# In a norm over nodes, GpSimd adds the shift, and VectorE takes the row of scales from PSUM

## The diff under test

VectorE writes the row of scales to PSUM bank 6 and not to SBUF, and does only the five multiplies by it. GpSimd does the five adds of beta, each behind the multiply of its part (semaphore `scaled`), and ScalarE's tanh waits for GpSimd's add (`shifted`). SyncE's load of the next rows into `rowv` waits for the five adds of GpSimd.

```diff
@@ SyncE
-            sp.wait_ge(bn_go, 3 + 2 * PARTS_N)
+            sp.wait_ge(shifted, PARTS_N)
             for e in range(NE):
                 sp.dma_start(rowv[:, e, :], A["L0_ffn_b2"][e].partition_broadcast(P)).then_inc(biases_in, 16)
@@ GpSimd
+            for n in range(PARTS_N):
+                ag = AG[:, PART * n:PART * n + PART, :]
+                gp.wait_ge(scaled, n + 1)
+                gp.tensor_tensor(ag, ag, rowv[:, 3, :].unsqueeze(1).to_broadcast([P, PART, D]), ALU.add).then_inc(shifted, 1)
             gp.wait_ge(begins_ready, 1)
@@ ScalarE
             for n, ag, sq in parts:
-                act.wait_ge(bn_go, 3 + PARTS_N + n + 1)
+                act.wait_ge(shifted, n + 1)
                 act.activation(ag, ag, ACT.Tanh).then_inc(act_bn, 1)
@@ VectorE
             v(ve.reciprocal(stat[:, 1, :], stat[:, 1, :]))
-            v(tt(stat[:, 1, :], stat[:, 1, :], rowv[:, 2, :], ALU.mult))
+            v(tt(B[6][:, 0:D], stat[:, 1, :], rowv[:, 2, :], ALU.mult))
             for n, ag, x1 in parts:
-                v(tt(ag, ag, wide(stat[:, 1, :]), ALU.mult))
-                tt(ag, ag, wide(rowv[:, 3, :]), ALU.add).then_inc(bn_go, 1)
+                tt(ag, ag, wide(B[6][:, 0:D]), ALU.mult).then_inc(scaled, 1)
```

More of the change, by code:

```diff
@@ L324, in build @@
         (consts, padded, x_in, src_padded, src_in, dst_in, weight_in, recs_filled, edges2_in, recs_zeroed, bd_zeroed, weights_in, signs,
-         vec_step, stats_ready, root_ready, cnt_ready, pre_ready, pos1_ready, wxt_ready, wxt_out, wc_ready,
+         scaled, shifted, vec_step, stats_ready, root_ready, cnt_ready, pre_ready, pos1_ready, wxt_ready, wxt_out, wc_ready,
          wc_out, hh_ready, xr_ready, tp_done, t_out, proj_done, proj_out, sup_ready, mlp_in, ag_zeroed,
@@ L334, in build @@
                 "consts padded x_in src_padded src_in dst_in weight_in recs_filled edges2_in recs_zeroed bd_zeroed weights_in signs "
-                "vec_step stats_ready root_ready cnt_ready pre_ready pos1_ready wxt_ready wxt_out wc_ready "
+                "scaled shifted vec_step stats_ready root_ready cnt_ready pre_ready pos1_ready wxt_ready wxt_out wc_ready "
                 "wc_out hh_ready xr_ready tp_done t_out proj_done proj_out sup_ready mlp_in ag_zeroed "
```

## The program it belongs to

```python
support = x @ _hamilton(weight)
msgs = edge_weight[:, None] * support[edge_col]
agg = jax.ops.segment_sum(msgs, edge_row, num_segments=n)
mean = jnp.mean(agg, axis=0)
var = jnp.mean(jnp.square(agg - mean), axis=0)
y = (agg - mean) * jax.lax.rsqrt(var + BN_EPS) * gamma + beta
return jnp.tanh(y)
...
x = x + _L0_gnn_ref(xn, ...) + _L0_mix_ref(xn[None], ...)[0]
x = x + _L0_ffn_ref(_layernorm(x, axis=-1)[None], ...)[0]
```

## Where the time went without the edit

| | before |
|---|---|
| median of 3 runs | 1680.53 us (1679.24 to 1683.08) |
| the profiled execution: time, span | 1680.78 us, 1678.9 us |
| busy in the span: TensorE / VectorE / ScalarE / GpSimd | 74% / 68% / 29% / 67% |
| granted TensorE clock, mean | 0.888 |

### Profiler output for the unedited kernel

One profiled execution on the slowest core, in us unless ns is written; L12 is line 12 of the kernel. 1 busy time (PEld: TensorE's weight loads), 2 busy tenths in 40 slices (PEclk: granted clock), 3 DMA queues, 4 the chain that ended last, 5 costly groups with the idle time before them and its releaser, 6 DMA issues. The chain is left out here.

```text
span 1678.9 us, 19164 instructions
## 1 busy us (share of the span) xinstructions
PE 1246.3 (74%) x4652; PEld 776.3 (46%) x4652; DVE 1148.9 (68%) x3562; ACT 486.8 (29%) x958; POOL 1121.7 (67%) x1166
## 2 busy tenths in 40 slices
PE   0007884699999788777677878884699999999505
PEld 0005741255556444444334444563656676666404
DVE  7985446788899689999789999857611323234347
ACT  0003521222221444444434444324321222222212
POOL 2777777777777677777777777750577777777500
PEclk9999965799999779999879999857599999999757
DMA  5001210000000233333333333373012121221542
GB/s 159 8 2 27 64 50 2 2 2 3 3 2 2 79 104 104 104 106 104 105 103 103 105 105 105 106 76 107 12 36 61 47 62 48 62 62 34 153 122 77
DMA packets 98457, 109.84 MB, mean 65 GB/s; under 512 B 41634, under 2 KB 81724, under 8 KB 98364
## 3 DMA queue, kind: packets, MB, share of 16 engines
q0 software_dynamic: 43520, 62.08, 15.8%
q1 hardware_dynamic: 41708, 42.01, 7.7%
q10 hardware_dynamic: 13136, 4.69, 1.1%
HBM read 85.66 MB, written 23.03 MB: 65 GB/s over the span
## 5 line engine op out<-in xcount | busy, mean ns | idle before, releaser
L545 POOL DMA_INDIRECT RT<-table,POSI x440 | 423.5, 962 | 139.5 <-PE bank L904 80.1
L533 POOL DMA_INDIRECT recs<-RS,POSI x392 | 390.1, 995 | 156.0 <-issue 123.7
L904 PE MATMUL bank<-RT 128*128 128x256 f32 x880 | 326.0, 460 | 105.7 <-ACT RT L664 50.8
L664 ACT ACTIVATE RT<-RR,RS 128x128 f32<-128x128 f16 x440 | 229.5, 525 | 328.4 <-PE bank L904 325.1
L559 POOL DMA_INDIRECT RR<-table,SRCSI x256 | 247.5, 967 | 81.3 <-issue 81.3
L904 PEld LDWEIGHTS bank<-RT 128*128 128x128 f32 x880 | 157.7, 213 | 239.3 <-ACT RT L664 146.5
L1321 DVE TENSOR_SCALAR RR<-iota,K,VAL 128x256 f16<-128x256 f16 x516 | 185.9, 360 | 9.4 <-PE bank L866 8.2
L1322 DVE TENSOR_SCALAR RR<-iota,K,KI 128x256 f16<-128x256 f16 x516 | 188.7, 366 | 0.0
L958 PE MATMUL bank<-XN,RQ 128*128 128x512 f32 (+1 forms) x448 | 181.0, 558 | 5.6 <-ACT RT L704 5.2
L969 PE MATMUL bank<-RQ,RT 128*128 128x256 f32 x800 | 176.1, 379 | 0.0
L969 PEld LDWEIGHTS bank<-RQ,RT 128*128 128x128 f32 x800 | 151.8, 190 | 28.2 <-issue 8.6
(11 more groups left out here) (384 smaller groups left out, 1660.0 us busy)
## 6 DMA issues: line engine op xcount, KB each, us to landing
RT<-table,POSI POOLq DMA_INDIRECT x440, 2.8
recs<-RS,POSI POOLq DMA_INDIRECT x392, 2.1
y_dram<-ring_n SPq DMA_DIRECT2D x20, 256.0 KB, 2.2
y_dram<-ring_t SPq DMA_DIRECT2D x20, 256.0 KB, 2.2
RQ<-in_L_ffn_W SPq DMA_DIRECT2D x2, 2048.0 KB, 11.9
RR<-table,SRCSI POOLq DMA_INDIRECT x256, 2.3
RQ<-y_dram SPq DMA_DIRECT2D x8, 512.0 KB, 7.7
RR<-y_dram SPq DMA_DIRECT2D x8, 512.0 KB, 12.6
```

Source lines behind the costliest of these rows:

```text
L533: gp.indirect_dma_start(recs, at_index(POSI, c), REC[:, c, :], None).then_inc(scattered[h], 16)
L545: gp.indirect_dma_start(ROWS[j % 16], None, table1, at_index(POSI, j)).then_inc(slot[j % 16], 16)
L664: act.activation(SW[j % 8], of_chunk[j // BUNCH % 2][:, :, j % BUNCH], ACT.Copy, scale=REC[:, j:j + 1, 2]).then_inc(sw_ready, 1)
L904: mm(B[j // 2 % 4][:, 0:D], SW[j % 8], ROWS[j % 16], start=(j % 2 == 0), stop=(j % 2 == 1)).then_inc(seg_done, 1)
```

## Forecast, written ahead of the run

VectorE alone was taken to set the norm's pace; five adds off it save 7.45 us, some 7.2 us at the first half (1673.3 us), or 2.3 us under exclusion (1678.2 us). Likeliest about 4 us: 1676.5 us, range 1672.5 to 1681.0.

## On the chip

Run time stayed within half a per cent, down by 0.29%.

The changed kernel takes 1676.79 us (median of 9 runs, 1675.08 to 1678.56) against 1680.89 us before (9 runs): ratio 0.9971, 95% interval 0.9959 to 0.9983, faster by 0.29%.

A forecast was written before the change was run, and what follows sets the result against it.

The forecast's parts named there:

- the norm's gain reaches the end nearly whole: After the norm, GpSimd's gathers wait only for their own issue, so nearly all the norm gains should reach the kernel's end.
- The cost of GpSimd's add: In the norm, a GpSimd add of 1280 elements takes 2.8 us, at 2.2 ns an element from its copy.
- even at twice that cost five adds would just about keep up: In the norm, GpSimd's five adds would just about keep up even at twice the estimated cost per element.
- the way to a slower kernel: GpSimd's first add late or over 6 us, adds into X waiting too: first half some 4 us later, 1684.5 us; slower 0.12.
- The gain without any disturbance: Five adds leave VectorE in the norm; the first half is done some 7.2 us earlier, giving 1673.3 us.
- Whether the engines exclude each other: VectorE's adds into X, both operands in SBUF, and GpSimd's adds wait for each other's whole instruction; about an even chance.
- The price of full exclusion: Adds into X wait for GpSimd's adds; third part's statistics end at 1179.5 us, 2.3 us of gain left: 1678.2 us.
- the third tanh is the last that the first half needs: In the norm, ScalarE's third tanh, the last the first half needs, is done at 1168.8 us, before VectorE at about 1171.4 us.
- The likeliest time of 1676.5 us: Whole kernel: a part of the gain, about 4 us, remains; faster by over 0.2% given 0.48.

## Afterwards

### Why the prediction's time was right, and which of its steps were not

The cause, outright: the change takes five adds of 1.49 us off VectorE, which set the pace of the norm, and puts them on GpSimd, which idled. This is worth 7.65 us up to VectorE's first add into X (14.65 us after the first multiply before, 7.00 us after it now). 4.03 us of it go back before the next layernorm can centre its first tile, 3.7 us of them since VectorE's adds into X and GpSimd's adds of the shift exclude each other: with adds into X that read one operand from PSUM only 0.3 us went back. 3.62 us stay in the norm; the kernel became 0.29% faster (interval 0.17% to 0.41%).

- That the norm's gain reaches the end nearly whole: it did. GpSimd's gathers behind the norm wait for nothing but their own issue (81.3 us in all before, 81.5 us after), and from the first centring to the mixing of the experts the profiled executions took 451.5 us before and 451.4 us after.
- The cost of GpSimd's add, estimated at 2.8 us from a copy of 392 elements in 865 ns: right, 2.89 us undisturbed. The Trainium skill (GPSIMD Engine Reference, "Performance versus the Vector engine") gives 4497 ns for such an add of 2048 values; by length alone that is an estimate of 2.81 us, and the trace, with 2.89 us, agrees nearly.
- That even at twice that cost five adds would just about keep up: not by the forecast's own figures. At 5.6 us an add the fifth tanh is estimated to end at 1188.4 us, and the square root that the first centring needs, which started at 1183.41 us before, stands behind it.
- That GpSimd might start several us late or take over 6 us an add, the way to a slower kernel: neither came. Its first add began 1.57 us after the first multiply did, and none took more than 4.12 us.
- The gain without any disturbance, forecast at 7.2 us: right in size. With the adds into X reading one operand from PSUM (the graph convolution's result is then left out of the sum), both engines ran at full pace, the norm's stretch was 7.33 us shorter than before and the kernel took 1673.20 us, ratio 0.9953 (0.9940 to 0.9967). That is 7.65 us up to the first add into X, less about 0.3 us more of waiting for the square root.
- Whether the engines exclude each other, given an even chance: they do, for whole instructions. An add into X took 2.40 us in place of 1.48 us: the one that started at 1167.21 us stood about 1 us until GpSimd's add ended at 1168.27 us, and GpSimd's next add, 4.12 us in place of 2.89 us, then stood until it was done. The multiplies, with the row in PSUM, stayed at 1.48 us beside GpSimd's adds. With the row put back into SBUF and the adds left on GpSimd, the last three of the five, those that met GpSimd's adds, took about 4.16 us each and the kernel came out slower than before, 1684.27 us, ratio 1.0020 (1.0011 to 1.0029). The Trainium skill (SBUF — State Buffer, "Summary: rules for kernel authors") says that the later of two such instructions is blocked until the first ends; the traces agree.
- The price of full exclusion, forecast as 2.3 us left of 7.2: a miss, 3.62 us were left. Two terms were off, in opposite directions. The turns were priced too high: the forecast had the multiplies end 7.45 us after the first began, just after GpSimd's third add had started; VectorE came to the first add into X after 7.00 us, late in GpSimd's second add, and waited about 0.2 us there and not for a whole add of GpSimd. The third part's statistics ended 18.61 us after the first multiply, not 21.9 us, 3.3 us sooner. What stands between the statistics and the first centring was taken to cost what it did before: it took back 2.0 us, 0.80 us in a tiny add and 1.18 us in the wait for the square root.
- That the third tanh is the last that the first half needs: wrong. In ScalarE's order the square root for the first half stands behind all five tanhs and a table load of 1.28 us. Before, ScalarE was through with them at 1174.91 us and waited 8.49 us for VectorE's moments (mean and variance of each node); now the last tanh ends at 1177.74 us, VectorE's moments are ready at 1177.8 us, and the root starts only at 1179.06 us, after the load.
- The likeliest time of 1676.5 us, against 1676.79 us, therefore rests on a wrong split: it was set between no exclusion and exclusion at 2.3 us. In truth there is full exclusion at a lower price in the adds, and a wait for ScalarE that the forecast didn't have. That the two errors left a time 0.3 us from the forecast is luck.

The 4.03 us that go back add up: the three adds into X of the first half took 1.68 + 2.40 + 2.40 us in place of 1.48 + 1.47 + 1.47 us, 2.06 us more; a tiny add of 128 x 15 values for the moments was held 0.98 us in place of 0.18 us beside GpSimd's last add, 0.80 us more; and VectorE waited 1.61 us in place of 0.43 us for the square root, 1.18 us more. The rows of before that this is measured against, from the fifth tanh to the first centring (L1503 is the add into X, L1135 the tiny add, L588 and L1146 the root and its reciprocal):

```profile
1172.35 1.27 ACT L684 ACTIVATE XN<-XN 128x1280 f32<-128x1280 f32 x1 [1.66 <-DVE XN L1499]
1173.63 1.28 ACT L588 ACT_TABLE_LOAD   x1
...
1175.40 1.47 DVE L1503 TENSOR_TENSOR X<-X,XN 128x1280 f32<-128x1280 f32 x1
...
1178.55 1.47 DVE L1503 TENSOR_TENSOR X<-X,XN 128x1280 f32<-128x1280 f32 x1
...
1181.83 0.18 DVE L1135 TENSOR_TENSOR mv<-st 128x15 f32<-128x15 f32 x1
...
1183.41 0.31 ACT L588 ACTIVATE rstd<-mv,epsc 128x15 f32<-128x15 f32 x1 [8.49 <-DVEq L1142]
1183.75 0.25 DVE L1146 RECIPROCAL rstd<-rstd 128x15 f32<-128x15 f32 x1 [0.43 <-ACT rstd L588]
1184.03 0.74 DVE L1529 TENSOR_SCALAR ring_n<-X,mv,rstd 128x256 f32<-128x256 f32 x2
```

Moving the row of scales to PSUM is needed for the gain, though it gives nothing alone: with only that done, the kernel stayed at 0.9998 (0.9988 to 1.0009) of before and the multiplies at 1.48 us. It keeps five multiplies from taking turns with GpSimd's adds.

### What to carry to other kernels

When elementwise work goes to GpSimd, look at which VectorE instructions fall beside it: those with one input in PSUM ran at full pace here, those with both in SBUF took turns with GpSimd, so a row or a tile moved to PSUM can decide between a gain and a loss. An engine that takes work over may finish later than the one that gave it up, as long as the consumers come one by one: here GpSimd ended its fifth add 19.6 us after the first multiply began, where VectorE had ended it after 14.7 us, and the kernel still gained. Check what the other engines have queued behind the last of it, a table load included. A wait of this kind showed in these profiles as a longer instruction, not as idle time.

### What the runs showed of the hardware that was not expected

With all operands in SBUF, VectorE's queue of multiplies that waited for nothing didn't keep its turn, which had been left open: from the third multiply on, multiply and GpSimd add alternated, about 4.1 us a pair, and both engines were shown as busy 4.16 and 4.12 us an instruction for work of 1.48 and 2.89 us. Even an add of 15 values a partition was held up, 0.98 us in place of 0.18 us.
